# Logits in column quarters, and expert rows accumulated straight into the output, in a Mamba and mixture-of-experts kernel

## The diff under test

The logits are computed with the ten weight columns, padded to 32, as the stationary operand: eight matmuls of 512 tokens, four to a PSUM bank in 32-row quarters, then copied and transposed back. Of the layer norm, half of the rows move from ScalarE to VectorE, and the copies of the transposed rows move from VectorE to ScalarE; `x` is loaded on two queues. The products `aU` that feed the decay matrices move from GpSimd to VectorE (six quads, both heads in one instruction) and ScalarE (two quads). The scaling of `w_out` moves behind the decays. `slot_rows` and the final stage are gone: `x` is copied from DRAM to `out` during the scan, the Mamba rows are added to `out` by accumulating transfers of GpSimd, and each block's result rows are added to `out` by an accumulating indirect transfer. A put waits for the put two before it, and for the last one too where the expert changes. In the expert blocks VectorE loads the offsets in pairs rather than eight at a time and copies `w3` as well, so TensorE no longer loads offsets.

```diff
-                t = pe.matmul(bank[7][:, NL * r:NL * r + NL], xnT[:, P * r:P * r + P],
-                              w_small[:, :], start=True, stop=True)
+                    t = pe.matmul(bank[4 + k][LG * g:LG * g + LG, :], w_small[:, :], xnT[:, W * i:W * i + W],
+                                  start=True, stop=True)
...
+                    t = pe.transpose(bank[6 + k][:, P * m:P * m + P], lgT[k][:, P * m:P * m + P], ident[:, :])
...
-        def make_aU(k):                            # GpSimd
-            gp.tensor_tensor(aU_g[k % 2]...)
+        def make_aU(k):                            # VectorE
+            i = BY_VECTOR[k]
+            if k >= 2:
+                ve_.wait_ge(p_D, HEADS * (BY_VECTOR[k - 2] + 1))
+            ve_.tensor_tensor(aU_v[k % 2].rearrange("p (h m t) -> p h m t", h=HEADS, m=Q), ...)
...
+        def add_mamba(r):                          # GpSimd
+            gp.wait_ge(x_out, 16 * BATCH * (r + 1))
+            gp.wait_ge(s_out, r + 1)
             for b in range(BATCH):
+                gp.dma_start(out_v[r][:, b], mamba_out[:, Q * r + KC * b:Q * r + KC * b + KC, :],
+                             accum_op=ALU.add).then_inc(m_out[BATCH * r + b] if r < EARLY else b_out, 16)
...
             scatter(2 if i > 1 else 14)
+            if i >= 3:
+                add_mamba(i - 3)
...
-        def put(g, w):
-            gp.wait_ge(m_yo, R8 * g + w + 1)
+        def put(j):
+            g, w = j // R8, j % R8
+            if j >= 1:
+                before_ = gp.value_load(put_wait[0:1, j:j + 1], min_val=16, max_val=16 * (LIST // R8 + 1))
+                gp.wait_ge(m_out[(j - 2) % R8], landed(j - 2))
+                gp.wait_ge(m_out[(j - 1) % R8], before_)
+            gp.wait_ge(m_yo, j + 1)
             gp.wait_ge(m_in[w], 16 * (g + 1))
             gp.indirect_dma_start(
-                out=slot_rows, out_offset=...,
-                in_=yo[w], in_offset=None, bounds_check=bound, oob_is_err=False).then_inc(m_out[w], 16)
+                out=token_rows, out_offset=...,
+                in_=yo[w], in_offset=None, bounds_check=bound, oob_is_err=False,
+                compute_op=ALU.add).then_inc(m_out[w], 16)
...
-                if w == 0:                         # VectorE, fetch
-                    n = min(R8, BLOCKS - j) if fixed(j) else R8
+                if w % 2 == 0:
+                    n = min(2, BLOCKS - j) if fixed(j) else 2
...
+            def fetch_w3(g, w):
+                ve_.tensor_copy(w3c[w % 2], w_exp[:, bass.ds(offs[w % 2] + 2 * HID, HC * D)]).then_inc(m_w3, 1)
...
-                t = pe.matmul(bank[3][:, 0:D], am[1 - v][:, P * k:P * k + P],
-                              w_exp[:, bass.ds(off + 2 * HID + D * k, D)], start=(k == 0), stop=(k == HC - 1))
+                t = pe.matmul(bank[3][:, 0:D], am[1 - v][:, P * k:P * k + P],
+                              w3c[1 - v][:, D * k:D * k + D], start=(k == 0), stop=(k == HC - 1))
...
-            for i in range(QUADS):                 # VectorE, then a store on ScalarE's queue
-                ve_.wait_ge(y_in[i], 16 * BATCH)
-                ve_.tensor_tensor(res[i], ys[i][:, :, 0, :], ys[i][:, :, 1, :], ALU.add).then_inc(f_sum, 1)
-                ve_.wait_ge(f_sum, i + 1)
-                ve_.tensor_tensor(res[i], res[i], quad(acc, i), ALU.add).then_inc(f_res, 1)
```

More of the change, by code:

```diff
@@ L136, in build @@
         acc = sb("acc", [P, TILES, D])
+        w3c = [acc[:, HC * v:HC * v + HC, :].rearrange("p c d -> p (c d)") for v in range(2)]
         xnT = sb("xnT", [P, TILES * P])
@@ L178, in build @@
         xdt = [t.rearrange("p (q h n) -> p q h n", q=Q, h=HEADS) for t in xdt_flat]
-        aU_g = [xdt_flat[0][:, W * k:W * k + W] for k in range(2)]
-        aU_a = [xdt_flat[1][:, W * k:W * k + W] for k in range(2)]
+        aU_v = xdt_flat
+        aU_a = [t.rearrange("p h n -> p (h n)") for t in (xT[1], zs[1])]
         cd = [carve([W]) for _ in range(2)]
@@ L189, in build @@
         used[0] = early
[L190 to L196, removed]
+        stats = [carve([Q, 6]) for _ in range(QUADS)]
+        mean_var = [carve([Q, 2]) for _ in range(QUADS)]
+        ve = [carve([Q]) for _ in range(QUADS)]
+        rstd = [carve([Q]) for _ in range(QUADS)]
+        nbias = [carve([Q]) for _ in range(QUADS)]
+        assert used[0] <= early + W
+        lgT = [xT[0][:, 1, :], bcT[1]]
         used[0] = split
@@ L245, in build @@
         w3_zero = sem("w3_zeroed")
[L246 to L249, removed]
+        x_in = sems("x_in", QUADS)
+        a_stats, a_mv, a_ve, a_rstd, a_nb, a_norm_v, a_norm_s, a_tr, a_cpT = (
+            sem(n) for n in ("ln_stats", "ln_mean_var", "ln_ve", "ln_rstd", "ln_bias", "ln_normed_vector",
+                             "ln_normed_scalar", "ln_transposed", "xnT_ready"))
+        l_zero, l_rows, l_cp, l_cols = (
+            sem(n) for n in ("router_weights_zeroed", "logit_rows", "logit_rows_copied", "logits_ready"))
         v_link = sem("vector_step")
@@ L307, in build @@
         DECAYS = [(i, h) for i in range(QUADS) for h in range(HEADS)]
-        BY_SCALAR = [n for n, (i, h) in enumerate(DECAYS) if i >= 3 and h == 1]
-        BY_GPSIMD = [n for n in range(len(DECAYS)) if n not in BY_SCALAR]
+        BY_SCALAR = [3, 6]
+        BY_VECTOR = [i for i in range(QUADS) if i not in BY_SCALAR]
         decay_bank = [bank[4], bank[7]]
@@ L320, in take_over_b, with landed, load_x @@
             eng.wait_ge(r_dest, 1)
+        def landed(j):
+            return 16 * (j // R8 + 2)
         def results_out(eng):
             for w in range(R8):
-                eng.wait_ge(m_out[w], 16 * (-(-(BLOCKS - w) // R8)))
+                eng.wait_ge(m_out[w], landed(BLOCKS - 1 - (BLOCKS - 1 - w) % R8))
         @block.sync
         def _(sp):
[L331 to L340, removed]
+            def load_x(i, b):
+                sp.dma_start(acc[:, Q * i + KC * b:Q * i + KC * b + KC, :], u_v[i][:, b]).then_inc(x_in[i], 16)
             def small_weights():
@@ L350, in small_weights @@
                 sp.dma_start(w_in[:, :], in_projT).then_inc(wts, 16)
-            rolled(sp, QUADS, XD, 0, XD, load_x)
+            for i in range(QUADS):
+                load_x(i, 0)
+            sp.wait_ge(l_zero, 1)
+            sp.dma_start(w_small[:, 0:E], gateT).then_inc(wts_route, 16)
+            sp.dma_start(w_small[:, E:NL], in_projT[:, 2 * DI + 2 * DS:]).then_inc(wts_route, 16)
             small_weights()
@@ L382, in feed @@
                                  src[h].partition_broadcast(DS)).then_inc(e_in[w], 16)
+                for b in range(BATCH):
+                    sp.dma_start(out_runs[i][b], u_runs[i][b]).then_inc(x_out, 16)
                 sp.wait_ge(s_xs, 3 * i + 3)
@@ new lines, in _, with ln @@
+            for b in range(BATCH):
+                gp.iota(rows[:, :, :].bitcast(U32)[:, :, D + 1].rearrange("p (i b k) -> p b i k", b=BATCH, k=KC)[:, b],
+                        [[KC * P, QUADS], [P, KC]], base=SEQ * b, channel_multiplier=1).then_inc(c_done, 1)
+            def ln(i):
+                gp.wait_ge(a_mv, i + 1)
+                gp.tensor_tensor(ve[i], mean_var[i][:, :, 1], eps_c[:, :], ALU.add).then_inc(a_ve, 1)
+                gp.wait_ge(a_ve, i + 1)
+                gp.tensor_tensor(rstd[i], ve[i], neg_half[:, :], ALU.pow).then_inc(a_rstd, 1)
@@ new lines, in _ @@
+            gp.wait_ge(c_done, 12 + BATCH)
+            for i in range(QUADS):
+                ln(i)
+            EARLY = R8 // BATCH
+            def add_mamba(r):
+                gp.wait_ge(x_out, 16 * BATCH * (r + 1))
+                gp.wait_ge(s_out, r + 1)
+                for b in range(BATCH):
+                    gp.dma_start(out_v[r][:, b], mamba_out[:, Q * r + KC * b:Q * r + KC * b + KC, :],
+                                 accum_op=ALU.add).then_inc(m_out[BATCH * r + b] if r < EARLY else b_out, 16)
@@ L506, in _ @@
             assert not all_rows
-            bound = gp.to_reg(N * TOP_K - 1)
-            def put(g, w):
-                gp.wait_ge(m_yo, R8 * g + w + 1)
+            for w in range(R8):
+                gp.wait_ge(m_out[w], 16)
+            gp.wait_ge(b_out, 16 * BATCH * (QUADS - 1 - EARLY))
+            gp.wait_ge(r_put, 1)
+            bound = gp.to_reg(N - 1)
+            def put(j):
[5 more added lines that the diff above has]
+                gp.wait_ge(m_yo, j + 1)
@@ L518, in _ @@
+                    compute_op=ALU.add).then_inc(m_out[w], 16)
+            LAST_MAMBA = 3
             for j in range(BLOCKS):
-                put(j // R8, j % R8)
+                if j == LAST_MAMBA:
+                    gp.wait_ge(m_out[j - 1], landed(j - 1))
+                    gp.wait_ge(m_out[j - 2], landed(j - 2))
+                    add_mamba(QUADS - 1)
+                    gp.wait_ge(b_out, 16 * BATCH * (QUADS - EARLY))
+                put(j)
+            results_out(gp)
         @block.scalar
@@ L523, in _, with copy_xnT, copy_logit_rows @@
         def _(act):
-            def norm(g, w):
-                i = XD * g + w
```

(154 more changed lines are left out.)

154 lines of the change are left out of this document (53 added, 101 removed).

## What the kernel has to compute

```python
xn = layernorm(x)                                  # x: 2 x 2048 x 128, float32
x = x + mamba2(xn, ...) + moe(xn, gate_w, w1, w2, w3)

# mamba2: zxbcdt = xn @ in_proj.T; a causal convolution of 4 taps and silu;
# state = state * exp(dt*A) + dt * x B^T;  y = state C + D x;
# y * silu(z), RMS norm, @ out_proj.T
# moe, 8 experts of hidden size 341, the best 2 of every token:
logits = xn @ gate_w.T
top_vals, top_idx = top_k(logits, 2); top_w = softmax(top_vals)
out[n] = sum over the two e of top_w * (silu(xn @ w1[e].T) * (xn @ w2[e].T)) @ w3[e].T
```

## The kernel as it stood

| | before |
|---|---|
| time, median of 3 runs (range) | 374.13 us (373.55 to 374.8) |
| the profiled execution: its own time / span of its trace | 373.01 us / 371.2 us |
| busy PE / DVE / ACT / POOL, us of the span | 314.2 / 234.5 / 191.2 / 182.0 |
| PE busy in 185 to 345 us (the expert blocks) | 155.17 of 160.00 us |
| PE busy in 345 to 372 us (the end) | 0.93 of 27.00 us |
| DVE busy in 35 to 60 us | 23.90 of 25.00 us |
| POOL busy in 135 to 160 us (scan) | 16.12 of 25.00 us |

### Profiler output for the unedited kernel

How to read it: one execution, slowest core, us unless ns; L and a number is a source line. 1 busy time by engine, 2 the same in 40 slices (tenths; PEclk the granted TensorE clock), 3 DMA queues, 4 the chain that set the end, 5 groups by cost and what they waited for, 6 DMA issues and landing times.

```text
span 371.2 us, 8024 instructions
## 1 busy us (share of the span) xinstructions
PE 314.2 (85%) x2400; PEld 263.1 (71%) x2401; DVE 234.5 (63%) x490; ACT 191.2 (52%) x493; POOL 182.0 (49%) x213
## 2 busy tenths in 40 slices
PE   0799885989999999998799999999999999999200
PEld 0696322467575675767789999999999999999100
DVE  7825999598989789898533435444444444444574
ACT  4832778665856858566145444444544454544100
POOL 8710680784767668667424444444444444544300
PEclk9999999899999999998999999999999999999755
DMA  6799410331322303212201222212112212121299
GB/s 168 212 407 358 104 32 0 92 93 47 100 59 73 87 30 99 70 59 59 69 19 59 61 60 56 71 54 57 52 57 57 64 47 64 57 60 36 62 317 302
DMA packets 41043, 35.55 MB, mean 96 GB/s; under 512 B 6083, under 2 KB 36655, under 8 KB 41021
## 3 DMA queue, kind: packets, MB, share of 16 engines
q1 hardware_dynamic: 32349, 24.71, 23.6%
q0 software_dynamic: 4320, 8.47, 6.7%
q10 hardware_dynamic: 4352, 2.10, 1.9%
HBM read 17.78 MB, written 15.84 MB: 91 GB/s over the span
## 4 chain that ended last, share of the span: by engine, by line
issue 34%; POOL 32%; PE 14%; DVE 7%; ACT 5%; DMA 4%; SPq 2%; POOLq 0%; DVEq 0%; ACTq 0%
POOL slot_rows L514 18%; POOL sorted_rows L488 10%; PE bank L1078 3%; DMA work<-slot_rows 2%; SPq L408 2%; DVE work L793 2%; POOL work L472 2%; PE bank L1136 2%; PE bank L1070 2%; POOL work L504 1%; PE bank L1098 1%; PE bank L1092 1%; PE bank L1199 1%; PE bank L1225 1%; ACT work L595 1%
## 5 line engine op out<-in xcount | busy, mean ns | idle before, releaser
L1267 PE MATMUL bank<-work 128*128 128x128 f32 x852 | 115.3, 276 | 4.5 <-DVE work L1008 3.8
L514 POOL DMA_INDIRECT slot_rows<-work x71 | 70.1, 987 | 84.3 <-ACT work L706 81.4
L1267 PEld LDWEIGHTS bank<-work 128*128 128x128 f32 x852 | 106.3, 192 | 6.2 <-issue 5.1
L488 POOL DMA_INDIRECT sorted_rows<-rows,dest x64 | 72.8, 1138 | 28.3 <-issue 18.4
L1019 DVE TENSOR_TENSOR work<-bank,work 128x384 f32<-128x384 f32 x71 | 39.5, 556 | 69.5 <-PE bank L1267 67.9
L1300 PE MATMUL bank<-w_exp,work 128*128 x426 | 59.3, 275 | 0.7 <-ACT work L706 0.7
L793 DVE SCALAR_TENSOR_TENSOR work<-work,w_conv 128x512 f32<-128x512 f32 x72 | 55.8, 822 | 0.7 <-ACT work L546 0.2
L706 ACT ACTIVATE work<-bank,work 128x128 f32<-128x128 f32 x71 | 26.1, 368 | 56.5 <-PE bank L1300 56.5
L1300 PEld LDWEIGHTS bank<-w_exp,work 128*128 128x128 f32 x426 | 53.3, 192 | 0.8 <-issue 0.8
L698 ACT ACTIVATE work<-bank 128x384 f32<-128x384 f32 x71 | 34.9, 492 | 28.4 <-PE bank L1267 28.3
L1008 DVE COPY work<-w_exp 128x682 f32 x71 | 36.2, 511 | 18.0 <-PE bank L1267 14.5
(11 more groups left out here) (155 smaller groups left out, 439.7 us busy)
## 6 DMA issues: line engine op xcount, KB each, us to landing
sorted_rows<-work SPq DMA_DIRECT2D x9, 520.0 KB, 6.3
work<-sorted_rows SPq DMA_DIRECT2D x71, 65.0 KB, 1.9
work<-slot_rows SPq DMA_DIRECT2D x16, 256.0 KB, 6.0
acc<-in_u SPq DMA_DIRECT2D x16, 128.0 KB, 2.6
work<-ecum_rows SPq DMA_DIRECT2D x16, 128.0 KB, 3.2
work<-work SPq DMA_DIRECT2D x16, 128.0 KB
out<-work ACTq DMA_DIRECT2D x16, 128.0 KB, 5.8
w_exp<-in_w1T SPq DMA_DIRECT2D x1, 1364.0 KB
```

What stands on the lines that cost most here:

```text
L488: gp.indirect_dma_start(out=sorted_rows, out_offset=bass.IndirectOffsetOnAxis(ap=dest[:, s, r:r + 1], axis=0), in_=rows[:, r, :], in_offse ...
L514: gp.indirect_dma_start(out=slot_rows, out_offset=bass.IndirectOffsetOnAxis(ap=xin[w][:, D + 1:D + 2].bitcast(U32), axis=0), in_=yo[w], in ...
L1267: t = pe.matmul(to[:, P * k:P * k + P], weights[:, P * k:P * k + P], x, start=True, stop=True)
```

## A guess before measuring

TensorE was taken to set the expert blocks' pace, 2.11 us a block. From 374.1 us, minus 20 (end), minus 6 (blocks), plus 2 (scan), plus 2 (front) gave 352 us; range 342 to 366 us in 8 cases of 10.

## Timing with the edit

The kernel now needs 4.0% less time.

The changed kernel takes 360.72 us (median of 4 runs, 360.29 to 360.85); the kernel before took 373.84 us beside it (372.98 to 374.8). The ratio is 0.9603, with a 95% interval of 0.9553 to 0.9653 (as recorded; the two medians themselves give 0.9649): 13.1 us faster by the medians. The profiled execution took 360.63 us, its span is 358.9 us.

A forecast was written before the change was run, and what follows sets the result against it.

The forecast's parts named there:

- The end: After the last put: loads, additions and stores, 21.7 us, go; 1.5 us given back for read and write; gain 20 us.
- At a landing below 4.2 us nothing is lost.: Chain of puts in expert blocks: with two in flight, puts landing in under 4.2 us cost the blocks no time.
- the rival: Put chain: landing of 5.2 us makes blocks 2.6 us, 71 blocks lose 35 us, end near 387 us; slower 0.10.
- two losses of 2 us each: Scan: 2 us lost to GpSimd's two more transfers a step; front: 2 us lost to wide matmuls and products on VectorE.
- The expert blocks: Eight or nine gaps of 1.0 us from loading offsets, some 8 us, shrink as TensorE loads none; gain counted 6 us.
- The front: Before the scan: small logit matmuls and GpSimd products go, but wide matmuls and VectorE's products cost more; loss 2 us.
- The scan: GpSimd gets two more transfers a step; its 2.58 us wait for VectorE should hide nearly all; loss 2 us.

## Looking back

### Why the prediction was right in direction and 8.7 us short

**The main cause.** The kernel is 13.1 us faster, inside the stated range of 342 to 366 us. The largest gain is the final stage that is gone, the loads, additions and stores behind the last block: the time from the last put (GpSimd's transfer of a block's result rows) to the end fell from 24.4 to 7.1 us, by 17.3 us. The new puts give 10.7 us of it back: with the old output path put back (plain puts, and the final stage), the changed kernel's blocks ended 7.1 us earlier and its last put followed 0.8 instead of 4.4 us after the last result row. That kernel took 366.2 us, so the output path is worth 5.5 us net, and the other parts of the change 7.5 us (in its profile, 4.2 us in the expert blocks and 1.6 us ahead of them).

**The end: right mechanism, size off.** The forecast let the kernel end when the last accumulating put has landed and counted 20 us. Counting from the last put it is 17.3 us. Such puts land 2.7 to 4.1 us after they begin (median 3.3 us), within what the forecast allowed (2.8 us, and 1.5 us more for adding); but 4.7 us without any traced work lie between the last packet and the end of the span, where before it was 0.8 us. With the waits for the last puts moved from GpSimd to SP, 3.7 us of this were still there (last put at 353.2 us, packets until about 355.5 us, end at 359.3 us), so most of it is not GpSimd's waiting; its nature stays open.

**The step that failed: "At a landing below 4.2 us nothing is lost."** The forecast priced the rival as a chain of puts with two in flight and found it harmless at this landing time. For the wait on the put two before it that held: the landing was 2.7 to 4.1 us, and that wait cost GpSimd under 2 us in all. But 10.7 us were lost all the same, since two other waits of the diff were not in the sum. The first is the addition of the last quad's Mamba rows between puts 2 and 3: the puts stand 9.85 us apart there, rows for later blocks are not loaded, TensorE waits 3.24 us, and its granted clock is 0.66 over the ten microseconds around that, a part of them at 1.2 instead of 2.4 GHz. With only this addition left out the kernel took 354.0 us instead of 360.7 us and the blocks 157.8 us instead of 164.2 us (1.1 us of the gain is an earlier start of the blocks). The second is the wait for the last put where the expert changes and the rows of the two blocks can be the same tokens: seven times a put idles 2.2 to 2.6 us instead of 0.3 us, about 14 us in all, while at 1.86 us a put against 2.12 us a block only 0.26 us a put is regained. Some 60 puts without such a wait regain 16 us, so the lag hardly shrinks. With rows of its own for each put, and so without these waits, the kernel took 353.7 us, and the last put followed its row by 1.0 us. With both taken away it took 350.6 us, close to the forecast of 352 us: the forecast is that of a kernel whose puts hold nothing up. That it is so close is partly luck. Two gains were put too high (20 us at the end for 17.2 us, 6 us in the blocks for 4.0 us), and two losses of 2 us each did not come; the errors cancel.

The accumulating put's longer issue (1.56 us for 0.97 us, medians) is not a cause of its own: with both waits gone, the same puts waited for ScalarE, and the blocks took 157.2 us.

The Trainium skill, "DMA: Bandwidth & Descriptors", section "Rules for kernel authors", says that an accumulating transfer reads its destination and writes it later with nothing holding the bytes, so that an earlier one to the same bytes has to be awaited by its semaphore. That is why the kernel has these waits; no run here left them out over shared rows.

**The expert blocks: size off, the cause shown only in part.** The forecast counted 6 us, for eight or nine gaps of 1.0 us that shrink when TensorE no longer loads offsets. In the kernel before, TensorE idled in seven such gaps, 3.8 us in all, and what came last each time was VectorE's copy of `w1` and `w2` (who waited for whom, us in total, times, longest us):

```profile
PE bank L1267 <- DVE work L1008: 3.8, 7, 0.7
```

In the code this copy stands behind VectorE's own load of eight offsets, so it is not shown that TensorE's loads made the gap. With only the copies of `w3` and the offsets in pairs in the kernel before, which changes the loads of both engines at once, the blocks took 157.5 us instead of 161.2 us: 3.7 us. Once in eight blocks a gap of 0.4 us stayed of the 1.0 us. Pairs are loaded four times in eight blocks, so a load alone does not make it; the loops of the engines, eight blocks long, turn at the same place, and no run separates the two. In the changed kernel the puts' backlog ate this gain and more (164.2 us).

**The front: wrong sign.** The forecast took 2 us of loss, from wide matmuls behind the last transpose and products on VectorE. But the eight wide matmuls took 2.9 us in all, and the instruction that makes the decays' input began at 33.3 us instead of 39.7 us, the one that makes the last destinations at 57.5 us instead of 64.6 us. The products cost VectorE less than their 7.2 us, as the rows of its 72 instructions of the convolution suggest, before and then after:

```profile
L793 DVE SCALAR_TENSOR_TENSOR work<-work,w_conv 128x512 f32<-128x512 f32 x72 | 55.8, 822 | 0.7 <-ACT work L546 0.2
...
L808 DVE SCALAR_TENSOR_TENSOR work<-work,w_conv 128x512 f32<-128x512 f32 x72 | 50.6, 747 | 2.5 <-ACT work L563 1.9
```

The first nine of them stood beside GpSimd's products in the kernel before and took 1.35 us each; with no products on GpSimd the first nine took 0.75 us each, 5.3 us less together. No run separates the parts of the front. Of the 6 to 7 us only 1.7 us arrive at the first block. The decays' last exponential, at 56.0 us instead of 59.8 us, has kept 3.8 us; and in 80 to 84 us the granted clock is 0.66 in the changed kernel (a part of them at 1.2 instead of 2.4 GHz, behind a wait of TensorE of 1.34 us for a transfer) and 1.00 before.

**The scan: the wait hid the transfers, and the loss did not come.** The forecast took 2 us of loss for GpSimd's two more transfers a step. The 2.6 us in which GpSimd waited for VectorE before are now filled by 2.6 us of transfers, and the step is 15.2 instead of 15.3 us. From the scan's first power operation on GpSimd to the first block the lead over the kernel before goes from 1.9 to 1.7 us, so 0.2 us were lost. The timeline of the changed kernel's GpSimd shows the filled gap:

```profile
162.97 0.96 POOL L476 DMA_INDIRECT sorted_rows<-rows,dest  x1 [0.30 <-issue]
163.93 2.59 POOL L463 DMA_DIRECT2D out<-xnT  x2
166.50 1.08 POOL L491 TENSOR_TENSOR work<-work,neg_half 128x4 f32<-128x4 f32 x1
```

The slack is used up, though: no idle time is left before the power operation (L491). What one more transfer a step would cost, no run tried.

### What to carry to other kernels

When a separate last stage is folded into per-block transfers, price the chain of these transfers with every wait in it (the ordinary one, the rarer one where groups change, and anything put between them), and compare its mean rate, not its best, with the rate of the blocks. A ring of buffers hides a delay only up to its depth, and makes it good only if the chain is faster than the blocks: here puts about 6 us late cost TensorE 1.2 us in all, puts about 9 us late cost it 3.2 us at once, and at 1.86 us against 2.12 us a delay of 8 us needs some 30 blocks without another (an estimate from these steps). A delay in stores comes back through the ring as missing input, far from the store.

### What the runs showed that was not expected

- Sixteen matmul instructions of 128x512 with 32 stationary columns, 0.86 us each, took 2.9 us together; twelve with 128 stationary columns took 7.2 us. The quarters write different partitions of a bank. The Trainium skill, "TensorEngine Tiling (Array Packing)", section "Key Properties", says that tiles work independently and can run matmuls in parallel; this trace agrees, with 13.8 us of instruction time in 2.9 us.
- An accumulating indirect transfer of 128 rows of 512 bytes occupies GpSimd 1.56 us, a plain one 0.97 us (medians of 71).
- VectorE's instructions over 128x512 took 1.35 us beside GpSimd's elementwise products and 0.75 us without them.
- A kernel whose last work is a put of GpSimd ended 6.1 to 7.8 us after that put began, though its last packets moved 3.7 to 5 us before that end.
